# One semaphore mark per PSUM accumulator at the end of the expert sum in a hybrid transformer layer

### What is the reference?

```python
def _expert(xf, w1, w3, w2):
    return jax.nn.silu(xf @ w1) * (xf @ w3) @ w2
logits = xf @ router_w + router_b
# gates: softmax over the 2 best of 8 experts, 0 for the others
routed = jax.vmap(_expert, in_axes=(None, 0, 0, 0))(xf, routed_w1, routed_w3, routed_w2)
routed_out = jnp.einsum('etd,te->td', routed, gates)
shared_out = jax.vmap(_expert, in_axes=(None, 0, 0, 0))(xf, shared_w1, shared_w3, shared_w2).sum(axis=0)
return (routed_out + shared_out)
...
x = x + _L0_attn_a_ref(_layernorm(x, axis=-1), ...)
x = x + _L0_ffn_ref(_layernorm(x, axis=-1), ...)
x = x + _L0_attn_b_ref(_layernorm(x, axis=-1), ...)
x = x + _L0_ffn_ref(_layernorm(x, axis=-1), ...)
```

### Which lines change?

In the last expert, the fourth and last matmul of each bank now raises the semaphore for every `j` and not for `j = 3` alone, and the eviction of bank `j` waits for that bank's own mark. The helper that counts marks also puts, before an instruction that raises the semaphore, a wait of the engine for its own previous mark, unless another wait stood between the two.

```diff
-                        m_B = 0
+                        m_Bj = {}
                         for pos in range(NE_ALL):
                             e = EORD[pos]
                             sl = pos % 2
                             k.wait("t", "v", mhe[e])
                             k.wait_dma("t", w2mk[pos])
+                            lastpos = (pos == NE_ALL - 1)
                             for j in range(NT):
                                 for hc in range(4):
                                     k.op("t", lambda t, e=e, sl=sl, j=j, hc=hc,
...
                                              start=(pos == 0 and hc == 0),
                                              stop=(pos == NE_ALL - 1 and hc == 3),
                                              skip_group_check=True),
-                                         inc=(j == NT - 1 and hc == 3))
+                                         inc=((lastpos or j == NT - 1) and hc == 3))
+                                if lastpos:
+                                    m_Bj[j] = k.cnt["t"]
                             bufm[("f_w2_t", sl)] = k.cnt["t"]
                             m_B = k.cnt["t"]
...
                         for j in range(NT):
-                            accs[j]["wmark"] = m_B
-                            k.wait("v", "t", m_B)
+                            accs[j]["wmark"] = m_Bj[j]
+                            k.wait("v", "t", m_Bj[j])
                             k.wait_dma("v", bufm.get("xout_store"))
                             mev = k.op("v", lambda v, j=j, dh=dh, a_=accs[j],
```

### What does the profiler show before the change?

One profiled execution on the slowest core, in us unless ns is written; L12 is line 12 of the kernel. 1 busy time (PEld: TensorE's weight loads), 2 busy tenths in 40 slices (PEclk: granted clock), 3 DMA queues, 4 the chain that ended last, 5 costly groups with the idle time before them and its releaser, 6 DMA issues.

```text
span 8189.8 us, 94294 instructions; the slowest of 8 cores (8139.7 to 8189.8 us)
## 1 busy us (share of the span) xinstructions
PE 6445.3 (79%) x32824; PEld 3008.8 (37%) x32824; DVE 2310.3 (28%) x5754; ACT 1762.9 (22%) x2914; POOL 381.9 (5%) x702
## 2 busy tenths in 40 slices
PE   0198989977988788886677777878769887888788
PEld 0044444433333333332233434444433333333333
DVE  0133333232232223322543222121122332233222
ACT  0011111110111001110135544645630110011010
POOL 1000000000000000000000000000000000000000
PEclk9977677779999999998565566566569999999999
DMA  9800010023333343333010000000013333333333
GB/s 119 99 21 21 21 42 21 11 104 130 125 142 145 130 152 113 149 139 118 11 42 1 21 21 21 1 21 11 1 62 137 131 144 134 144 116 147 134 139 124
DMA packets 167315, 689.34 MB, mean 84 GB/s; under 512 B 14512, under 2 KB 45360, under 8 KB 125904
## 3 DMA queue, kind: packets, MB, share of 16 engines
q0 software_dynamic: 132880, 548.84, 21.7%
q1 hardware_dynamic: 33984, 134.48, 4.6%
HBM read 661.59 MB, written 98.60 MB: 93 GB/s over the span
## 4 chain that ended last, share of the span: by engine, by line
PE 66%; DMA 12%; DVE 8%; issue 6%; another core or an unknown queue 5%; ACT 2%; DVEq 1%; SPq 0%; ACTq 0%; POOLq 0%
PE pf L1044 13%; PE pf L1035 13%; PE pf L1343 10%; PE pf L1107 9%; DMA f_w2s<-ffw 7%; PE pf L1383 4%; PE pf L419 3%; PE pf L439 3%; DMA xf<-Xa 2%; PE pf L621 1%; PE pf L748 1%; PE pf L753 1%; DMA xf<-x 1%; PE pf L798 1%
## 5 line engine op out<-in xcount | busy, mean ns | idle before, releaser
L1035 PE MATMUL pf<-xnT,f_w1s 128*128 128x512 bf16 x5120 | 1258.7, 390 | 238.9 <-DVE f_G L971 238.8
L1107 PE MATMUL pf<-f_w2s,f_H1G 128*128 128x512 bf16 x5120 | 1155.0, 382 | 243.4 <-DMA f_w2s<-ffw 185.6
L1044 PE MATMUL pf<-xnT,f_w3s 128*128 128x512 bf16 x5120 | 1224.0, 382 | 28.3 <-DVE f_G L971 27.7
L1366 ACT ACTIVATE b_PT<-pf,alibi_sb 128x512 bf16<-128x512 f32 (+3 forms) x1657 | 1009.2, 619 | 660.7 <-PE pf L1343 550.8
L1343 PE MATMUL pf<-b_QT,b_Kz 128*128 128x512 bf16 (+3 forms) x1657 | 853.3, 515 | 251.7 <-DVE b_Vaug L1274 5.4
L1107 PEld LDWEIGHTS pf<-f_w2s,f_H1G 128*128 128x128 bf16 x5120 | 487.8, 98 | 910.7 <-issue 372.8
L1035 PEld LDWEIGHTS pf<-xnT,f_w1s 128*128 128x128 bf16 x5120 | 496.9, 100 | 873.5 <-issue 333.4
L1044 PEld LDWEIGHTS pf<-xnT,f_w3s 128*128 128x128 bf16 x5120 | 502.8, 99 | 660.0 <-issue 92.9
L1054 ACT ACTIVATE f_sA<-pf 128x512 bf16<-128x512 f32 x640 | 382.2, 597 | 1676.7 <-PE pf L1035 1608.2
L1383 PE MATMUL pf<-b_Vaug,b_PT 128*128 128x65 bf16 x5565 | 608.4, 244 | 97.2 <-ACT b_PT L1366 84.5
L1062 DVE SCALAR_TENSOR_TENSOR f_t<-pf,f_sA 128x512 bf16<-128x512 f32 x512 | 354.2, 692 | 1062.7 <-PE pf L1044 1020.3
(11 more groups left out here) (185 smaller groups left out, 4611.1 us busy)
## 6 DMA issues: line engine op xcount, KB each, us to landing
f_w1s<-ffw POOLq DMA_DIRECT2D x160, 1024.0 KB, 5.3
f_w3s<-ffw POOLq DMA_DIRECT2D x160, 1024.0 KB, 7.7
f_w2s<-ffw POOLq DMA_DIRECT2D x320, 512.0 KB, 3.9
Xa<-xout SPq DMA_DIRECT2D x16, 2048.0 KB
xf<-Xa SPq DMA_DIRECT2D x16, 2048.0 KB
xf<-x SPq DMA_DIRECT2D x8, 2048.0 KB
ffw<-f_w POOLq DMA_DIRECT2D x16, 1024.0 KB, 46.2
Xb<-xout SPq DMA_DIRECT2D x8, 2048.0 KB
```

What stands on the lines that cost most here:

```text
L1035: slot=slot: t.matmul(pA_["t"][:, 0:CH], w1s[:, sl, ic, 128 * hc:128 * hc + 128], xnT[slot][:, ic, :], start=(ic == 0), stop=(ic == 7)),
L1044: slot=slot: t.matmul(pB_["t"][:, 0:CH], w3s[:, sl, ic, 128 * hc:128 * hc + 128], xnT[slot][:, ic, :], start=(ic == 0), stop=(ic == 7)),
L1107: pos=pos, a_=accs[j]: t.matmul(a_["t"][:, 0:512], H1G[:, e, hc, 128 * j:128 * j + 128], w2s[:, sl, hc, :], start=(pos == 0 and hc == 0), ...
L1366: j0=j0, pS=pS: s.activation(PTs[ki % 4][:, j0:qc], pS["t"][:, j0:qc], AF.Exp, bias=alibi_sb[:, col:col + 1]),
```

### How fast was the old version?

| | before |
|---|---|
| time, median of 2 runs | 8481.59 us (8468.33 to 8494.85) |
| the profiled execution's own time | 8191.33 us |
| its span, slowest core | 8189.8 us |
| PE busy | 6445.3 us, 79% |
| DVE busy | 2310.3 us, 28% |
| DMA in the chain that ended last | 12%, of it 7% `f_w2s` |
| L1107 matmuls | 5120, 1155.0 us busy, 243.4 us idle before them |
| L1127 evictions | 128, 692 ns each |
| `f_w2s` load, 512 KB | 3.9 us from issue to landing (median) |
| granted TensorE clock, mean | 0.814 of full speed |

### Faster or slower?

Run time stayed within half a per cent, down by 0.24%.

The changed kernel takes 0.9976 times the time of the kernel before, with a 95% interval from 0.9965 to 0.9987: about 20 us less. By their times, the two runs before the prediction (8468 and 8495 us) belong to a slower state, which 7 of 17 executions of the kernel before and 13 of 19 of the changed kernel show, with a lower granted TensorE clock on the cores of one die or of both; without these the medians are 8199.3 us (10 runs) and 8180.3 us (6 runs), and what follows leaves such dies out unless it gives their clock.

What follows compares the result with a forecast made beforehand. PE was taken to be held by evictions between the column halves and at chunk ends. Gains of 15 + 7 + 5 = 27 us, 0.3%, led to a forecast of 8460 us, between 8415 and 8500.

Steps and rivals of the forecast that it cites:

- the pause between the two column halves: Between the column halves, PE's wait for two evictions goes; about 1.1 of 1.9 us stay won, some 15 us over 16 places.
- the chunk end: `xf` load issued 2.4 us earlier into full queues; 0.5 us won at each of 14 chunk ends, 7 us.
- upper bound for this term: Between the column halves, the gain is at most PE's whole wait for two evictions, 24.9 us in 13 places.
- the `w2` load for the second position: Between the halves, position 1's load, still issued at the last matmul, lands at 7363.0; PE needed it at about 7364.1.
- The rival: Each of 96 extra marks makes PE wait 0.5 us: 46 us lost, 8500 us; slower by over 2% had chance 0.01.

### Why was the prediction right in its sum and wrong in its time?

**The direction and the size of the gain were right.** Forecast were 27 us less, 0.3%; the ratio is 0.9976 (0.9965 to 0.9987), 20 us less.

**The time was wrong, because of its base.** The forecast took 27 us off the 8481.59 us of the two timed runs, which is 8454.6 us, and put 8460 us with a range from 8415 to 8500. The profiled execution, from which every term was read, took 8191.33 us, 3.4% less than those two, and the kernel before has a median of 8199.3 us in the comparison. The changed kernel takes 8180.3 us, far below the range. Two timed runs and a profile that stand 290 us apart, when the two runs differ by 27 us, are at two levels of time; the range should have said for which one it is.

**The main cause of the gain is the pause between the two column halves, as forecast.** PE stood 1.92 us there while VectorE emptied two of the banks that the second half needs. With marks per bank this gap is 0.43 us on average. With the marks between the halves alone, the mean span of the cores fell by 18 us (8169.7 to 8151.4 us). With those at the chunk end alone it did not fall (8170.8 us). The forecast's upper bound for this term, 24.9 us in 13 places, came from the list of waits; by the starts of the matmuls PE stood there in all 16 places of that core, 31 us.

**That not all of the pause is won was right too.** The forecast said that the `w2` load for the second position is still issued at the last matmul, so that PE loses about 0.8 us to it and 1.1 us of 1.9 us stay. It put 15 us for 16 such places, though 16 x 1.1 is 17.6. Measured as a mean over all chunks, PE's gap before the second position rose from none to 0.67 us, and the one before the first fell by 1.49 us. The output phase became 0.88 us shorter (84.24 to 83.36 us), 14 us over 16 chunks.

**At the chunk end the mechanism was right and the term had the wrong sign.** The forecast was that the store of `xout` and the load of `xf`, issued 2.4 us earlier behind three hidden evictions, would find the DMA queues full of weights at 420 GB/s, and that 0.5 us of 2.4 us would stay in each of 14 chunk ends. The load did go out 2.4 us earlier (1.40 and not 3.81 us after the last matmul). It then took 17.7 us and not 14.6 us, and PE restarted 0.65 us later than before, in place of 0.5 us earlier: over 12 chunk ends 8 us lost where 6 us were to be won. The packets show where the time went (means over these chunk ends). The store, issued 2.4 us earlier, moved its first packet at 5.0 us after the last matmul, where it was 5.3 us before: it stood behind the weights for 4.1 us. From that first packet to the last one of the `xf` load it then took 13.5 us and not 12.6 us. When the weights ahead of the load were cut to one eighth, the store's first packet came 0.9 us after its issue, the load took 13.4 or 13.5 us with old and new marks, the chunk end fell from 30.1 to 27.7 us with the new marks, and they were worth 61 us and not 20 us. When all weights were kept but half of them held back until the load had landed, the marks were worth 45 us and the chunk end fell from 30.2 to 27.8 us. So the gain that the chunk end could give was lost to bytes that the queues held already.

By the Trainium skill, page "DMA: Bandwidth & Descriptors", section "Issuing engines are not separate DMA queues", transfers started by different engines end up on the same 16 DMA engines and interleave. The trace agrees in the main: between 5 and 8 us after the last matmul of the changed kernel both move, GpSimd's loads at 228, 237 and 93 GB/s and SyncE's store at 62, 144 and 323 GB/s in bins of 1 us, where GpSimd's had 390 to 404 GB/s alone. But for 4.1 us behind its issue nothing of the store moved.

**Two chunk ends were counted in the wrong group.** The forecast had 0.5 us for each of 14 chunk ends. Two of them have no `xf` load behind them, since the load for the last chunk was made earlier. There PE waits only for the `xnT` copies and the gates, and the chunk end fell from 13.93 to 10.54 us, 3.4 us each. This made up for most of the 8 us.

**The rival did not come.** The forecast's way to slower was that each extra mark costs PE a wait for its own previous mark, 0.5 us each, 46 us for 96 marks (at 0.5 us it would be 48). The last position with the three extra marks takes 3.65 us, the same as without them (mean from its first matmul to the end of its last, before the second half). That the wait is over by then, since three more matmuls of 0.22 us stand between two marks, fits this but was not measured by itself.

### What carries over to other kernels?

Before counting on an earlier transfer, look at the traffic between its issue and its landing. If the queues run at their full rate all that time, an earlier issue moves little or nothing, and what counts is which bytes stand ahead. Here the same marks were worth 20 us with the weights ahead of the activation load, and 45 us with half of them behind it. Where the profiled and the timed executions differ by more than their scatter, settle first which of the two times the forecast is for.

The chunk end has a further cause that nothing here tests. PE waits there for the gates, and the gates don't read the `xf` load. In the chunk shown of the kernel before, PE is through with their logits at 7410.8 us. But in VectorE's program layer norm's statistics of the chunk after, which need the load, stand ahead of the gates: VectorE stands idle for 11.5 us until 7420.4, and PE restarts 12.9 us later. By the order of the program alone, gates put ahead of these statistics would not wait for the load; what that is worth was not run.

### What did the runs show of the hardware?

A transfer of SyncE that is issued while GpSimd's weight loads fill the queues starts late: the first packet of the store came 4.1 us after its issue in the changed kernel, 2.0 us in the kernel before, and 0.9 us where the queues were empty. The last weight packet moved too, from 6.5 to 8.4 us after the last matmul.

Around the place where the two meet, the sum of both is lower too. In bins of 1 us (a packet's bytes counted at its end), averaged over the chunk ends, the rate of the changed kernel fell to 264 and 296 GB/s between 4 and 6 us after the last matmul, where the kernel before held 415 and 430 GB/s; in the same stretch the 8 KB weight packets took 0.52 us on average at the worst, against 0.32 us. But this hollow alone doesn't explain the later landing. The kernel before has one that is shallower and longer (333 to 384 GB/s between 9 and 16 us), which costs about as much, and a hollow down to about 228 GB/s is also there when store and load run alone, some 5 us after the store's first packet. The same 8.85 MB took 0.65 us longer in all. What causes the hollows, and how the 0.65 us divide between them, was not isolated.

The rate of 410 to 437 GB/s of one core was reached with all 8 cores running the kernel. The Trainium skill, page "DMA: Bandwidth & Descriptors", section "Specifications", gives 435 GB/s as the ceiling of the fabric and about 358 GB/s as the limit of the memory for each core. The slices are near the first and above the second; whether the neighbour core was transferring at the same moments can't be read, since the cores' traces share no start of time.
